# Residual added on TensorE ahead of the output projection, in a four-block transformer kernel on 8 cores

### What does this kernel compute?

```python
# L1, first attention
att = _mha(tgt, tgt, tgt, ...)             # ends with  out @ wo + bo
out = _layernorm(att + tgt, sa_g, sa_b)
# L2: attention, then a recurrence over 256 steps
x = residual + _mha(x, base_n, W_qkv, b_qkv, W_o, b_o)
xn = _layernorm(x, g2, beta2)              # x itself is used again after the recurrence
U = (xn @ W_in.T + b_in) @ Bmat
x = x + ssm_out + mod
# L3: two attentions and a feed-forward part
x = mha(q, k, v, self_mask, NUM_HEADS) @ Wo1 + bo1
target = layer_norm(x + target, g1, b1, 1e-05)
x = mha(target @ Wq, context @ Wk, context @ Wv, cross_mask, NUM_HEADS) @ Wo2 + bo2
target = layer_norm(x + target, g2, b2, 1e-05)
h = jax.nn.gelu(target @ W1 + bf1, approximate=False)
return layer_norm(h @ W2 + bf2 + target, g3, b3, 1e-06)
```

### What was edited?

For five kinds of step (named in `SEEDED`; seven instances in all) TensorE first multiplies the identity by R into the bank, and the projection is accumulated on top of it. VectorE takes the statistics and the centring straight from PSUM; the bank is released after the centring. In L2 the sum is copied to X after the centring. A semaphore for each lane tells when R is ready. The three order strings of both phases change in places, as do the lists of which engine copies the transposes (`COPIES1`, `COPIES3`) and two places of the filler lists.

```diff
+RESIDUALS = {"l0_fc2": 1, "out_projection l1s": 2, "out_projection l2a": 3, "out_projection l3c": 1, "ff2 l3c": 2}
+SEEDED = {"out_projection l1s", "out_projection l2a", "out_projection l3s", "out_projection l3c", "ff2 l3c"}
...
-COPIES1 = "CACAADDABDAAAAAAAABABDADCDCDDDDADDBA"
+COPIES1 = "CACAADDABDAAAAAAAABACCBCDDCCCDCADDBA"
-COPIES3 = "DDBCBDBC"
+COPIES3 = "CDBCBCBC"
 TENSOR_ORDER1 = (
-    "1001011s0t1s0t0v0st0vt0vv0t10st00vt1vvt1v010011010s01tstv1tsvt00vvt0s0t0v01v1010ts1t0vv01ts10t11vvt1"
-    "1ts0v1vts1tvvt0st0vv1t1st1vvtstvvts0tv0vtvt1v10000111100s1t1s0tvvt0t1vv1001101")
+    "0010111s0t1s0t0v0st0vt0vv0t10st0v0t1vvt1v010011010s01tstvv1tst0v0v0ts0t00v1v1010ts1t0vv01ts10t11vt1v"
+    "1ts01vvt1s0t0vvts1t1vvtstvv1tsvtts0tvvt0vt1vv10000111100s1t1s0tvvt0t1vv1001101")
...
 TENSOR_ORDER3 = (
-    "01010s1ssts0t1vvt1t0vv01010ss1sttsvvtt0vv00000")
+    "01010s1ssts0t1vt1vt0vv01100ss1ststvtvt0vv00000")
 SCALAR_ORDER3 = (
-    "00eeeeeeekeeekeeeeee1K0100eeeeeeeekeeeeeeeeK000000")
+    "00eeeeeeeKeeekeeeeee1K0100eeeeeeeeeeeeKeeeeK000000")
 VECTOR_ORDER3 = (
-    "011mmmmmmmmm1Km0mmKmm1mmkK0k00010mmmm1mmmmkKmmmKmmmmmkK0k00000")
+    "011mmmmmmmm1kmm0mmKmmm1mkK0k00010mmmmmm1mmkmmmKmkmmmmkK0k00000")
...
-                steps_done({st.lane: st.after} | st.others)
+                seeded = st.name in SEEDED
+                steps_done(st.others if seeded else {st.lane: st.after} | st.others)
...
+                if seeded:
+
+                    if st.name != "out_projection l3s":
+                        pe.wait_ge(sig[f"residual_ready{st.lane}"], RESIDUALS[st.name])
+                    product(0, P, ident, tok["R"][:, s, :], stop=False)
+                    steps_done({st.lane: st.after})
...
-                    last = product(0, P, tile(feat["ZT"], s), weight(a.layer, f"o{a.n}"))
+                    last = product(0, P, tile(feat["ZT"], s), weight(a.layer, f"o{a.n}"), start=False)
...
-                                       start=(f == 0), stop=(f == FC - 1))
+                                       start=(f == 0 and not seeded), stop=(f == FC - 1))
...
-                dve.scalar_tensor_tensor(centred[s][:, :], src, moments[s][:, 0:1], row(gain),
-                                         op0=ALU.subtract, op1=ALU.mult).then_inc(vector_link, 1)
+                last = dve.scalar_tensor_tensor(centred[s][:, :], src, moments[s][:, 0:1], row(gain),
+                                                op0=ALU.subtract, op1=ALU.mult)
+                if st.name in SEEDED and st.a is not L2A:
+                    last.then_inc(sig["product_read"], 1)
+                    centred_at[s] = sig["product_read"], st.early
+                else:
+                    last.then_inc(vector_link, 1)
+                    centred_at[s] = vector_link, done[0]
...
-            def summed(new, product, st):
-
-                dve.wait_ge(vector_link, side[st.lane])
-                read_early(dve.tensor_tensor(new, product, tok["R"][:, st.lane, :], ALU.add), st)
...
                 elif w == "out_projection":
-                    new = X if a is L2A else Z
-                    summed(new, product, st)
-                    moments_of(new, st, gain)
+                    moments_of(product, st, gain)
+                    if a is L2A:
+                        read_early(dve.tensor_copy(X, product), st)
                     continue
...
-                    else:
-                        summed(Z, product, st)
-                    moments_of(Z, st, gain)
+                    moments_of(Z if a is L1S else product, st, gain)
```

More of the change, by code:

```diff
@@ L642 @@
 SCALAR_ORDER1 = (
-    "1001eeeeeeeeK0ee0eeeKkeee0KekeK0eeee1kKeeek00eeeekee1ekK100011eeeeeeee1eekeeeeeekKek0Kee0eeeKeeke00e"
-    "0ekK11ee100eeekK1ekK0eeekeee11eKee1kKeeee11eeKk0eeee1eeeeekeeeeeekeKekeee1eeKeeekeeeeeeKeekeeeeekee0"
-    "ekeeeeekeekK10000011111000eee111eeeeek0ekeeeeeeekK1000111")
+    "0011eeeeeeeeK0ee0keeeKeee0KeeKk0eeee1Kkeeeke00eeeeke1ekK100011eeeeeeee1ekeeeeeeekKek0Kee0eeeeKke00ee"
+    "0keK11ee100eeeKk1ekK0eeeeeek11eKek1Keeeee11eekK0eeee1eeeeKeeKeeeeee1eeKeeekeeeekeeeeeKeeeeeeKeKeee0e"
@@ L646 @@
+    "eekeeeeeKkK10000011111000eeee111eeeek0ekeeeeeeekK1000111")
 VECTOR_ORDER1 = (
-    "0101mmmmmmm0mk1mmmmmmmm100kmm0mmmmmm000m0mmmmmK0mKm01001101010101mm0mmmmmmkKmmmmmKmm1m0m0mmmmmmm010m"
-    "0mm1mmmm0m0101mmmmmmmm1011mmm0mmmm1m1kK10mmmmmmmm0kKmm1mKmmmmm01mmmK0mmmmmk11mmmKmmmmm1kmmmKmmmmm0Km"
-    "m0mKmmmmmK0101011100001011mm1mmmmmm1K0mmmmmKmmm0kK10101101")
+    "0101mmmm0mmmmk11mmmmmmmm00kmm0mmmmmm000m0mmmmKm0mKm01001101010101mm0mmmmmmkKmmmKmmmmm10m0m1mmmm0mm01"
+    "0mmmmmmm0m0101mmmmmmmm1011mmm0mmmm1m1kK10mmmmmmmm01kmmm0kmmmmm0kK1mmmkmmmmmK11mmmKmmmmmk1mmmmkmmmmk0"
@@ L650 @@
+    "mmmmm0Kmmmk0101011100001011mm1mmmmmm1K0mmmmmKmmm0kK10011101")
 TENSOR_ORDER3 = (
-    "01010s1ssts0t1vvt1t0vv01010ss1sttsvvtt0vv00000")
+    "01010s1ssts0t1vt1vt0vv01100ss1ststvtvt0vv00000")
 SCALAR_ORDER3 = (
-    "00eeeeeeekeeekeeeeee1K0100eeeeeeeekeeeeeeeeK000000")
+    "00eeeeeeeKeeekeeeeee1K0100eeeeeeeeeeeeKeeeeK000000")
 VECTOR_ORDER3 = (
-    "011mmmmmmmmm1Km0mmKmm1mmkK0k00010mmmm1mmmmkKmmmKmmmmmkK0k00000")
+    "011mmmmmmmm1kmm0mmKmmm1mkK0k00010mmmmmm1mmkmmmKmkmmmmkK0k00000")
 FILLERS1 = (
-    "0060016004100000000000000030000000001000000000000000242000500300000000000000000000000000000000000000"
+    "0500016004100000000000000030000000001000000000000000242000500300000000000000000000000000000000000000"
@@ L660 @@
 FILLERS3 = (
-    "0000030000000000000000000010301200300000000000000061010")
+    "0000030000000000000000000010031200300000000000000061010")
 PLAN1 = Plan([(L0S, 0), (L0S, 1), (L0C, 0), (L0C, 1), (L1C, 0), (L1C, 1), (L1S, 0), (L1S, 1), (L2A, 0), (L2A, 1)],
@@ L787, in build @@
                 "product_read", "scores_ready", "max_ready", "probs_ready", "turned_ready", "kept0", "kept1", "mixed_ready",
-                "half_placed")}
+                "half_placed", "residual_ready0", "residual_ready1")}
         vector_link = sem("vector_link")
@@ L1029, in lane_step @@
                     return
-                steps_done({st.lane: st.after} | st.others)
+                seeded = st.name in SEEDED
+                steps_done(st.others if seeded else {st.lane: st.after} | st.others)
                 if st.cored > 0 and fresh(sig["max_ready"], 4 * st.cored):
                     pe.wait_ge(sig["max_ready"], 4 * st.cored)
-                if st.before is not None and (st.before.early or st.before.lane != st.lane or st.before.k > st.after):
+                if st.before is not None and (seeded or st.before.early or st.before.lane != st.lane or st.before.k > st.after):
                     product_taken(st.before)
@@ L1417, in read_early @@
                 dve.wait_ge(sig["product_read"], st.early)
-            centred_at = [0] * TILES
+            centred_at = [None] * TILES
             def moments_of(src, st, gain):
@@ L1432, in moments_of @@
                 dve.wait_ge(sig[f"variance_ready{s}"], st.norm)
-                done[0] += 1
-                centred_at[s] = done[0]
-                dve.scalar_tensor_tensor(centred[s][:, :], src, moments[s][:, 0:1], row(gain),
-                                         op0=ALU.subtract, op1=ALU.mult).then_inc(vector_link, 1)
+                done[0] += st.name not in SEEDED or st.a is L2A
+                last = dve.scalar_tensor_tensor(centred[s][:, :], src, moments[s][:, 0:1], row(gain),
[6 more added lines that the diff above has]
+                    centred_at[s] = vector_link, done[0]
                 if ph == REDO:
@@ L1453, in layer_norm @@
                 s = st.lane
-                dve.wait_ge(vector_link, centred_at[s])
+                dve.wait_ge(*centred_at[s])
                 return dve.scalar_tensor_tensor(dst, centred[s][:, :], rstd[s][:, 0:1], shift,
@@ L1486, in place_queries @@
                 return last
-            side = [0] * TILES
             def ahead(ins, s):
-                done[0] += 1
-                ins.then_inc(vector_link, 1)
-                side[s] = done[0]
-            def summed(new, product, st):
-                dve.wait_ge(vector_link, side[st.lane])
-                read_early(dve.tensor_tensor(new, product, tok["R"][:, st.lane, :], ALU.add), st)
+                ins.then_inc(sig[f"residual_ready{s}"], 1)
             for kind, n, m, part in plan.vector_order:
@@ L1611, in vector_phase @@
                 elif w == "l0_fc2":
-                    dve.wait_ge(vector_link, side[s])
+                    dve.wait_ge(sig[f"residual_ready{s}"], RESIDUALS["l0_fc2"])
                     read_early(dve.scalar_tensor_tensor(Z, product, row_keep[:, 0, s:s + 1], R, op0=ALU.mult,
```

### What did one profiled run look like?

One profiled execution on the slowest core, in us unless ns is written; L12 is line 12 of the kernel. 1 busy time (PEld: TensorE's weight loads), 2 busy tenths in 40 slices (PEclk: granted clock), 3 DMA queues, 4 the chain that ended last, 5 costly groups with the idle time before them and its releaser, 6 DMA issues.

```text
span 202.4 us, 5297 instructions; the slowest of 8 cores (200.6 to 202.4 us)
## 1 busy us (share of the span) xinstructions
PE 174.3 (86%) x1889; PEld 122.4 (60%) x1889; DVE 148.3 (73%) x648; ACT 143.6 (71%) x518; POOL 17.1 (8%) x44
## 2 busy tenths in 40 slices
PE   7899788888979988999999777798799999799870
PEld 4556565556756766767666454466399677456640
DVE  0588697689997997969878888897340599569632
ACT  3089894089998997989889632788189498249820
POOL 8100202000011100000000222101000000100011
PEclk9999999999999999999999999999999999969999
DMA  6998989999600000000000000000000000000000
GB/s 100 288 333 226 273 129 303 356 330 363 241 8 3 0 5 0 3 0 3 2 5 0 0 3 0 0 5 0 0 5 0 3 0 0 2 3 0 3 0 24
DMA packets 3486, 15.29 MB, mean 76 GB/s; under 512 B 640, under 2 KB 2176, under 8 KB 2560
## 3 DMA queue, kind: packets, MB, share of 16 engines
q1 hardware_dynamic: 3456, 14.90, 25.3%
HBM read 14.83 MB, written 0.07 MB: 74 GB/s over the span
## 4 chain that ended last, share of the span: by engine, by line
PE 44%; ACT 17%; DVE 17%; DMA 8%; issue 8%; SPq 2%; POOL 1%; POOLq 0%; DVEq 0%
ACT probs L1302 12%; PE turned L1000 10%; PE scores L981 10%; DMA rows<-in_rows 8%; PE mixed L1020 6%; PE chain_ps L1042 5%; DVE probs L1399 3%; ACT probs_t L1314 3%; SPq L857 2%; DVE probs_t L1411 2%; PE scores L1185 2%; PE turned L1187 2%; PE scores L966 2%; PE scores L1042 2%; DVE stats L1426 1%
## 5 line engine op out<-in xcount | busy, mean ns | idle before, releaser
L1302 ACT ACTIVATE probs<-probs,minus_max 128x256 f32<-128x256 f32 (+1 forms) x176 | 85.5, 490 | 20.7 <-DVE minus_max L1399 20.5
L1000 PE MATMUL turned<-ident_in,probs 128*128 128x128 f32 x336 | 49.6, 281 | 3.3 <-ACT probs L1302 1.5
L1000 PEld LDWEIGHTS turned<-ident_in,probs 128*128 128x128 f32 x336 | 36.2, 141 | 15.0 <-ACT probs L1302 5.3
L1302 ACT ACTIVATION_READ_ACCUMULATOR probs<-probs,minus_max 128x1 f32 x176 | 33.6, 191 | 0.0
L1314 ACT ACTIVATE probs_t<-turned 128x512 f32<-128x512 f32 (+1 forms) x53 | 28.8, 562 | 3.8 <-PE turned L1000 3.7
L1399 DVE CUSTOM_DVE_ANT_0 probs<-scores,bias 128x256 f32<-128x256 f32 x64 | 23.4, 420 | 4.3 <-PE scores L981 4.0
L915 POOL TENSOR_TENSOR rstd<-moments,minus_half 128x1 f32<-128x1 f32 x21 | 11.6, 550 | 164.4 <-DVE moments L1430 164.4
L1411 DVE COPY probs_t<-turned 128x512 f32<-128x512 f32 (+1 forms) x35 | 22.9, 670 | 1.6 <-PE turned L1000 1.3
L925 PE MATMUL turned<-filler 128*128 128x384 bf16 x89 | 21.4, 351 | 1.2 <-POOL filler L889 1.2
L1399 DVE CUSTOM_DVE_ANT_0 probs<-scores,zeros 128x256 f32<-128x256 f32 x48 | 17.7, 418 | 1.7 <-PE scores L981 1.7
L1399 DVE DVE_READ_ACCUMULATOR2_ANT minus_max<- 128x1 f32 x176 | 14.5, 82 | 0.0
(11 more groups left out here) (229 smaller groups left out, 266.2 us busy)
## 6 DMA issues: line engine op xcount, KB each, us to landing
bias<-in_bias SPq DMA_DIRECT2D x4, 2048.0 KB, 33.0
w_l<-in_w_l SPq DMA_DIRECT2D x2, 1024.0 KB, 14.3
rows<-in_rows SPq DMA_DIRECT2D x1, 1728.0 KB, 16.5
rows<-in_rows SPq DMA_DIRECT2D x1, 448.0 KB, 6.6
w_l<-in_w_l SPq DMA_DIRECT2D x1, 384.0 KB, 14.8
w_l<-in_early SPq DMA_DIRECT2D x1, 320.0 KB, 5.3
w_l<-in_early SPq DMA_DIRECT2D x1, 192.0 KB, 3.5
w<-in_w SPq DMA_DIRECT2D x1, 192.0 KB, 16.9
```

The lines of the kernel that those rows point to most:

```text
L1000: last = pe.transpose(turned[:, half, q * S + c * P:q * S + (c + 1) * P], probs[gi % 2][:, 2 * half + q, c * P:(c + 1) * P], ident[:, :])
L1302: last = act.activation(out, out, ACT.Exp, bias=minus_max_of(a, s, m, slice(pos, pos + 1)), scale=-1.0, accum_out=sums[s][:, head(a, m, po ...
```

### What were the times without the change?

| what | value |
|---|---|
| time, median of 3 runs | 203.86 us (203.64 to 203.94) |
| the profiled execution's own time | 204.23 us |
| its span | 202.4 us (200.6 to 202.4 us over the 8 cores) |
| mean granted TensorE clock, by core | 0.991 to 1.000 of full speed |
| TensorE matmul busy | 174.3 us (86%) |
| VectorE busy | 148.3 us (73%) |
| ScalarE busy | 143.6 us (71%) |
| GpSimd busy | 17.1 us (8%) |
| chain that ended last | PE 44%, ACT 17%, DVE 17%, DMA 8%, issue 8% |

### What happened to the run time?

New time over old: 0.9868, so faster.

The kernel after takes 201.0 us (median of 4 runs, 200.78 to 201.25), against 203.78 us for the kernel before in the same comparison. The ratio is 0.9868, with a 95% interval of 0.9855 to 0.988: 2.8 us less. The profiled execution took 201.25 us with a span of 199.5 us on its slowest core.

A forecast was written before the change was run, and what follows sets the result against it. A dependent chain, not an engine's total, was taken as the bound. Four adds (1.3 us) less 0.1 us for the copy, plus one L1 add (0.3 us), gave 203.86 - 1.5 = 202.4 us, between 201.4 and 203.7.

The forecast's parts named there:

- the new orders were set at zero, within half a microsecond either way: Changed order strings: no net effect, within half a microsecond, since swaps in the dense first 110 us can do either.
- Four adds are certain to lie on the chain, 0.32 us each: Last L2 add, two L3 projections and the add at 197.5 us: removing them saves 4 x 0.32 = 1.3 us.
- The whole term of the adds: Four certain adds 1.3 us, less 0.1 us for the L2 copy, plus one L1 add 0.3 us: 1.5 us saved.
- The L2 copy may delay the scaling by 0.1 us: In L2 the remaining copy into X, behind the centring, may delay the scaling by about 0.1 us.
- Of the two L1 adds one counts, 0.3 us, and the other hides behind the other tile: In L1, from 112.3 us on, removing two adds saves 0.3 us, as the other tile hides one.
- The product with the identity hides in TensorE's wait: At the seeded projections, PE's extra product fits, or nearly, into PE's wait during the multiplication by ZT.
- Statistics and centring from PSUM are free: At the seeded steps, reading PSUM for statistics and centring was taken to cost nothing extra.
- The rival, banks held 0.9 us longer making TensorE wait in the dense stretches: In dense L1 and L2, PE waits for banks and R, outweighing the adds: about 204.6 us; chance of slower 0.09.

### Why was the prediction wrong?

The prediction was 202.4 us, between 201.4 and 203.7; the kernel took 201.0 us. The direction was right. The main cause of the measured 2.8 us is that the residual's adds left VectorE, and about half of the gain comes only when the order strings are changed with them. With the adds moved and all strings old the kernel took 202.37 us against 203.73 us, 1.36 us less. The new strings bring the other 1.37 us on top of that, 202.37 to 201.0 us. Without the moved adds they bring nothing in the time: 204.04 us against 203.73 us.

- **The step that failed: the new orders were set at zero, within half a microsecond either way.** With the adds on TensorE they brought 1.37 us: putting only those of L0 to L2 back gave 202.03 us, 1.03 us more than the kernel after, and putting only those of L3 back gave 201.33 us, 0.33 us more. The reasoning was that swaps in a dense stretch can do either. It looked at busy shares and not at which wait ends last. Inside the spans of the median core the strings bring 1.19 us on top of the moved adds. 0.35 us is in L0, where TensorE's idle time falls from 5.94 to 5.57 us at the same busy time. 0.54 us is between the 8th and the 11th normalisation, in L1, where ScalarE's last exponentials end 0.82 us earlier. The rest in L2 is under 0.1 us. In L3 it is 0.22 to 0.26 us: the kernel before has TensorE idle twice for 0.35 us behind a copy of VectorE, with the next scores ready to be issued, and the new order uses one of these waits.
- **Four adds are certain to lie on the chain, 0.32 us each.** Held. With the old strings the median core gained 0.25 us in L2, and 0.28, 0.36 and 0.33 us at the three adds of L3. In the trace after, the way from the start of ZT (VectorE's multiplication ahead of the projection) to the statistics at L3's second projection is 0.87 us instead of 1.19 us. The whole term of the adds was 1.5 us less; 1.36 us was measured in the time.
- **The L2 copy may delay the scaling by 0.1 us.** Held, 0.06 us: the scaling starts 0.64 us after the start of the power instead of 0.58 us.
- **Of the two L1 adds one counts, 0.3 us, and the other hides behind the other tile.** Held for the old strings: 0.25 us. The first tile's add stands on VectorE ahead of the second tile's `minus_max`, the first of the steps to the factors that TensorE needs next, but `minus_max` also waits for ScalarE's exponentials, and without the add it started only 0.06 us earlier. It is not so with the new strings: there the exponentials end 0.82 us earlier, the add's removal moves `minus_max` by 0.23 us, and the two adds of L1 cost 0.57 us, the difference at the 16th normalisation between the kernels with new strings and the adds on either engine (1.16 and 0.59 us ahead of the kernel before). This is most of the part that neither change gives alone.
- **The product with the identity hides in TensorE's wait.** Held: at L3's second projection it starts 0.12 us ahead of ZT's multiplication, and the projection starts 0.06 us after that ends. The Trainium skill (PSUM — Partial Sum Buffer, The four PSUM rules) says that a seed other than zero goes into a bank by an identity matmul that opens the accumulation, or is added when the bank has been evacuated. The kernel after has the first form; the kernel before is nearest to the second, as VectorE adds R while it reads the bank.
- **Statistics and centring from PSUM are free.** Held: 299 ns from PSUM against 294 ns from SBUF for the statistics, and 351 against 374 ns for the centring. The Trainium skill (VectorE: DVE Perf Modes, The TRN2 errata) lists 58 cycles of fixed cost for SBUF sources and 120 for PSUM sources at 0.96 GHz; by it each of the two would take 65 ns more from PSUM, an estimate from that page. The trace does not agree, and the measurement decides.
- **The rival, banks held 0.9 us longer making TensorE wait in the dense stretches.** It did not come about. With the adds on TensorE and the old strings no normalisation of the median core is later than before, and the last is 1.47 us earlier.

Shown by kernels with one part put back are the two halves of the gain and the split of the strings' half. Shown by the traces of all eight kernels, on their eight cores each, are the wait in L3 that the new strings fill and, in L1, the exponentials that hide the first add or leave it bare. Open are why the exponentials of L1 end earlier with the new strings, which of the strings does it, and the 0.1 us in L2 that also needs both changes.

One thing more stays open. With the adds on VectorE the new strings shortened the work of the median core by 0.75 us, yet the time was 204.04 us, 0.3 us more than before, since 3.1 us of it lay outside the longest span instead of 1.8 us. The new strings of L0 to L2 alone had 2.2 us there (203.84 us), those of L3 alone 2.1 us (203.60 us). No kernel with the adds on TensorE shows this. So what the strings are worth without the moved adds is 0.75 us inside the spans and nothing in the time, and no run tells why. Whether this extra belongs to the program's layout or to its start or end was not tried.

### What carries over to other kernels?

A change of order in a kernel that is bound by its chain can be worth as much as an operation taken off the chain; before setting it to zero, list the waits of the engine that ends last, and look whether the order moves ready work into one of them. When an operation is taken off an engine, ask also which other work queues behind it there, and what else that work waits for: in L1 the same two adds cost 0.25 us with one order, where ScalarE's exponentials hid the first of them, and 0.57 us with the other, where the exponentials ended earlier. And compare stretches on cores whose granted clock is the same, for one drop of the clock to 0.50 for a few microseconds looked here like most of a microsecond of gain.

### What did the runs show of the hardware?

VectorE's statistics of 128x128 fp32 values took 294 ns from SBUF and 299 ns from PSUM; a scalar_tensor_tensor with a second operand in SBUF took 374 ns with its first one in SBUF and 351 ns with it in PSUM. The time of an execution exceeded the longest core's span by 1.8 us in five of the kernels (1.74 to 1.89 us over all their runs). In the other three the medians were 2.1, 2.2 and 3.1 us (1.83 to 2.19, 2.13 to 2.38 and 2.73 to 3.27 us, ten runs each). So a shorter span is not by itself a shorter time at this size of difference.
